# Two expert layers in which the second half of the tokens runs five weight chunks behind the first

**Profiler page.** One profiled execution on the slowest core, in us unless ns is written; L12 is line 12 of the kernel. 1 busy time (PEld: TensorE's weight loads), 2 busy tenths in 40 slices (PEclk: granted clock), 3 DMA queues, 4 the chain that ended last, 5 costly groups with the idle time before them and its releaser, 6 DMA issues. The chain is left out here.

```text
span 1245.6 us, 17544 instructions
## 1 busy us (share of the span) xinstructions
PE 1045.7 (84%) x5964; PEld 829.7 (67%) x5964; DVE 830.6 (67%) x1279; ACT 600.6 (48%) x1183; POOL 367.1 (29%) x495
## 2 busy tenths in 40 slices
PE   4999459999999995599999975577767738999998
PEld 2787348888888885378888855344444526888886
DVE  3699865666566655476665686788888554666665
ACT  3222046655566554334334345588888433434442
POOL 0122024422234311022222253266665302222221
PEclk8999679999999998699999997799999868999999
DMA  3000010010000001134334400299999503443441
GB/s 120 13 10 0 1 62 35 1 34 34 34 34 28 6 9 56 53 95 127 113 108 126 122 22 1 57 181 178 182 189 181 117 32 116 126 124 105 119 126 51
DMA packets 156210, 97.36 MB, mean 78 GB/s; under 512 B 138625, under 2 KB 140289, under 8 KB 155905
## 3 DMA queue, kind: packets, MB, share of 16 engines
q1 hardware_dynamic: 156160, 96.75, 30.0%
HBM read 61.85 MB, written 1.31 MB: 51 GB/s over the span
## 5 line engine op out<-in xcount | busy, mean ns | idle before, releaser
L1950 DVE TENSOR_REDUCE qa_top<-qa_s 128x1 f32<-128x1024 f32 x128 | 151.5, 1219 | 24.8 <-PE qa_s L1886 23.5
L1975 ACT ACTIVATE qa_e<-qa_s,qa_shift,qa_sq 128x1024 int16<-128x1024 f32 x128 | 153.1, 1203 | 24.3 <-POOL qa_shift L1856 23.0
L1322 POOL TENSOR_TENSOR rb_moe_w<-rb_moe_raw,rb_moe_w 128x896 fp32r<-128x896 f32 x25 | 54.0, 2160 | 199.4 <-ACT rb_moe_w L1318 199.4
L1886 PE MATMUL qa_s<-qa_k_parts,hid 128*128 128x512 bf16 x256 | 79.9, 397 | 35.2 <-ACT qa_e L1975 19.6
L1322 POOL TENSOR_TENSOR tb_moe_w<-tb_moe_raw,tb_moe_w 128x896 fp32r<-128x896 f32 x24 | 50.8, 2117 | 180.2 <-ACT tb_moe_w L1318 180.2
L923 PE MATMUL ca_proj<-fT,ca_w 128*128 128x512 f32 x384 | 99.6, 407 | 3.2 <-DVE ca_w L1033 3.2
L1413 PE MATMUL rb_moe_acc<-rb_moe_a,rb_moe_w 128*128 128x512 f32 x300 | 80.2, 403 | 9.9 <-DVE rb_moe_a L1444 9.9
L1455 DVE TENSOR_TENSOR tb_moe_routed<-tb_moe_route_rows,tb_moe_gated 128x512 f32<-128x512 f32 x48 | 58.0, 1209 | 44.6 <-ACT tb_moe_gated L1393 44.6
L1455 DVE TENSOR_TENSOR rb_moe_routed<-rb_moe_route_rows,rb_moe_gated 128x512 f32<-128x512 f32 x50 | 57.6, 1152 | 43.6 <-ACT rb_moe_gated L1393 43.5
L837 POOL TENSOR_TENSOR ca_e<-ca_e,ca_inv 128x128 f32<-128x128 f32 x64 | 25.7, 402 | 204.2 <-DVE ca_inv L1088 204.1
L1424 PE MATMUL rb_moe_ps_g<-fT,rb_moe_w 128*128 128x512 f32 x300 | 80.7, 405 | 4.9 <-PEq L1171 4.9
(11 more groups left out here) (315 smaller groups left out, 2357.9 us busy)
## 6 DMA issues: line engine op xcount, KB each, us to landing
rb_moe_raw<-in_rb_moe_w SPq DMA_DIRECT2D x25, 448.0 KB, 4.4
tb_moe_raw<-in_tb_moe_w SPq DMA_DIRECT2D x24, 448.0 KB, 4.5
rb_moe_route_rows<-rb_moe_routes SPq DMA_DIRECT2D x26, 256.0 KB, 3.8
ca_raw<-in_ca_w SPq DMA_DIRECT2D x8, 768.0 KB, 4.3
tb_moe_route_rows<-tb_moe_routes SPq DMA_DIRECT2D x16, 384.0 KB, 3.7
tb_moe_route_rows<-tb_moe_routes SPq DMA_DIRECT2D x16, 256.0 KB, 4.0
ca_raw_o<-in_ca_wo SPq DMA_DIRECT2D x8, 256.0 KB, 2.7
tb_moe_route_rows<-tb_moe_routes SPq DMA_DIRECT2D x16, 128.0 KB, 3.2
```

The lines of the kernel that those rows point to most:

```text
L1322: self.c.nc.gpsimd.tensor_tensor(self.w[k][1][:], self.raw[k][:], f32(self.w[k][0][:]), ALU.subtract).then_inc(self.w_lo, 1)
L1886: ins = nc.tensor.matmul(ps_s[i % 3][:, half * HALF:(half + 1) * HALF], a.q_now[t % 2][:, h, :], a.k_parts[:, h // 2, half * HALF:(half + ...
L1950: nc.vector.tensor_reduce(top[:, i % 4:i % 4 + 1], ps_s[i % 3][:], AX.X, ALU.max, negate=True).then_inc(top_done, 1)
L1975: nc.scalar.activation(e[i % n_e][:], ps_s[i % 3][:], ACT.Exp, bias=shift[:, i % 4:i % 4 + 1], scale=a.sq[:, t, h:h + 1], accum_out=total[ ...
```

**Old kernel.**

- median of 3 runs: 1245.62 us (1244.97 to 1247.07)
- the profiled execution: 1247.33 us, span 1245.6 us
- PE busy, of the span: 1045.7 us (84%)
- DVE busy: 830.6 us (67%)
- ACT busy: 600.6 us (48%)
- POOL busy: 367.1 us (29%)
- granted TensorE clock, mean: 0.933 of full speed

**Reference program.**

```python
x = x + xattn0(layernorm(x), ctx)              # before the region of the change
# layer 0
hid  = h + causal_attention(rmsnorm(h))        # h = layernorm(x)
x2   = rmsnorm(hid)
probs = softmax(x2 @ gate_w.T);  top 4 of 16, renormalised -> wfull
routed = sum_e wfull[:, e] * ((silu(x2 @ Wg_e) * (x2 @ Wu_e)) @ Wd_e)   # 16 experts of 176 rows
shared = (silu(x2 @ Sg) * (x2 @ Su)) @ Sd                               # 352 rows, no routing
x = x + hid + routed + shared
# layer 1
q = fq_sym(layernorm(x) @ Wq + bq);  k, v = fq_sym(ctx @ Wkv + bkv)     # 8-bit steps, 16 heads of 16
x = x + fq_unsigned(softmax(q k^T)) v @ Wp + bp
probs = softmax(layernorm(x) @ gate.T);  top 8 of 32, cut where the cumulated share passes 0.8
x = x + sum_e combine[:, e] * ((silu(y @ Wg_e) * (y @ Wu_e)) @ Wd_e)    # 32 experts of 96 rows
```

**Change tried.** The functions `route`, `ExpertWeights`, `experts`, `routed_block`, `quantise`, `project_out`, `threshold_block` and `add_feature_major` are replaced by `Experts`, `Route`, `Turnover` (norm and transposes of one half) and two functions, `routed_layer` and `threshold_layer`, each of which is one block. The order of the work is a list of steps (chunk, half): half A begins alone and half B follows five chunks behind, so each layer has the same 50 and 48 steps as before. The weights stay in a ring of 8 slots (11 in the second layer). Norm, transposes, routing and addition are done for one half at a time and stand between steps; in the first layer the three chunks without routing come first, and the rounding of keys and values, their transposes, the splits of the projection's weights and half A's query projection stand between steps too. SiLU(gate) is multiplied with up first and with the routing row afterwards. The down product of a step runs two steps behind (`late_tails(1)`), in the second layer from the seventh step on, two to a step until it has caught up (`late_tails(6)`). Adding the projection's bias to `x` moves from `project_out` into the attention.

```diff
-def route(c, name, n_experts, top_k, expert_weights, threshold=None, shared=False):
-class ExpertWeights:
-def experts(c, name, n_chunks, weights, meanwhile=None, pool_last=None):
-def routed_block(c, keys_values):
-def quantise(c, a, keys_values):
-def project_out(c, a):
-def threshold_block(c, out):
+class Experts:
+    LEAD = 5
+        for s in range(n + self.LEAD):
+            if s < n:
+                self.steps.append((s, A))
+            if s >= self.LEAD:
+                self.steps.append((s - self.LEAD, B_))
...
+        self.w_lo.wait(pe, p + 1)                      # gate_up(pe, i), step i = (p, h)
+        if i >= 2:
+            self.silu_done.wait(pe, i - 1)
+        products(self.ps_g[i % 2][:], 0).then_inc(self.gate_done.sem, 1)
+        if i >= 1:
+            self.m_done.wait(pe, i)
+        products(self.ps_u[:], 1).then_inc(self.up_done.sem, 1)
...
+    def on_scalar(self, act, i):
+        self.silu(act, i)
+        for j in self.tails[i]:
+            self.take_hi(act, j)
+        self.splits_at(act, i)
+
+    def on_vector(self, dve, i):
+        for j in self.tails[i - 1] if i else ():
+            self.take_lo(dve, j)
+        self.multiply(dve, i)
+        for j in self.tails[i]:
+            self.multiply_routes(dve, j)
+
+    def on_tensor(self, pe, i):
+        self.gate_up(pe, i)
+        self.downs_after(pe, i)
...
+def late_tails(hold):
+            while i >= hold and j < i and len(now) < 2:
+                now.append(j)
+                j += 1
...
+def routed_layer(c, memory, to, kv):
+        keys_vector = {12 + 2 * n: n for n in range(10)}
+        keys_turned = {a_end - 13 + n: n for n in range(NPAIR)}
+        values_turned = {a_end: 0, a_end + 2: 1, a_end + 4: 2}
...
+            def _(pe):
+                for h in range(2):
+                    to.turn_tiles(pe, h, first_banks[h])
+                to.turn_back(pe, 0, kv.z_first[A], moe.acc[A])
+                to.wait_split(pe, 0)
+                route.logits(pe, A)
+                for i in range(N):
+                    if i == at[0, B_]:
+                        to.wait_split(pe, 1)
+                    moe.on_tensor(pe, i)
+                    if i == 0:
+                        to.turn_back(pe, 1, kv.z_first[B_], moe.acc[B_])
+                        route.turn_logits(pe, A)
+                    elif i == 2:
+                        route.turn_weights(pe, A)
+                    elif i == 4:
+                        to.wait_split(pe, 1)
+                        route.logits(pe, B_)
+                    elif i == 5:
+                        route.turn_logits(pe, B_)
+                    elif i == 8:
+                        route.turn_weights(pe, B_)
+                    elif i in keys_turned:
+                        kv.turn_keys(pe, keys_turned[i], x)
+                    elif i in values_turned:
+                        kv.turn_values(pe, values_turned[i], x)
+                    if i == a_end + 3:
+                        moe.summed.wait(pe, NC)
+                        to.turn_tiles(pe, A, moe.acc[A])
+                    elif i == a_end + 5:
+                        to.turn_back(pe, 2, kv.z[A], moe.acc[A])
+                to.wait_split(pe, 2)
+                kv.project_q(pe, A, moe.acc[A])
+                for j in moe.tails[N - 1]:
+                    moe.down(pe, j)
+                for n in range(3, NT):
+                    kv.turn_values(pe, n, x)
+                moe.summed.wait(pe, 2 * NC)
+                to.turn_tiles(pe, B_, moe.acc[B_])
+                kv.turn_queries(pe, A, moe.acc[A])
+                to.turn_back(pe, 3, kv.z[B_], moe.acc[B_])
+                to.wait_split(pe, 3)
+                kv.project_q(pe, B_, moe.acc[B_])
+                kv.turn_queries(pe, B_, moe.acc[B_])
...
+def threshold_layer(c, memory, to, kv, out):
+        moe = Experts(c, ctx, "tb_moe", memory, list(range(L1_CHUNKS)), spans_of([96] * 32, L1_CHUNKS), n_shared=0,
+                      first_slot=8, tails=late_tails(6), n_m=9, n_a=4, more_slots=3)
...
+                project_out(A)
+                project_out(B_)
+                to.turn_back(pe, 4, z[A], moe.acc[A])
+                to.wait_split(pe, 4)
+                for i in range(N):
+                    if i == at[0, B_]:
+                        to.wait_split(pe, 5)
+                    moe.on_tensor(pe, i)
+                    if i == 0:
+                        to.turn_back(pe, 5, z[B_], moe.acc[B_])
+                        route.logits(pe, A)
...
@@ attend, in the GpSimd program
+                    if h == LAG_V + 6:
+                        nc.gpsimd.tensor_tensor(c.x[:, t, :], c.x[:, t, :], a.bias_p[:], ALU.add)
```

More of the change, by code:

```diff
@@ L652, in _ @@
                         tile_work(pool, t)
[L655 to L696, removed]
 NH, DH, QHD = 16, 128, 192
@@ L1109 @@
 L1_CHUNKS = 32 * 96 // P
[L1110 to L1121, removed]
+WCOLS = 2 * NC * P + D
+TH = NT // 2
+A, B_ = 0, 1
 def spans_of(sizes, n_chunks):
@@ new lines, in tiles_of, with cols_of, root_on_scalar, root_on_vector @@
+def tiles_of(h):
+    return slice(h * TH, (h + 1) * TH)
+def cols_of(h):
+    return slice(h * HALF, (h + 1) * HALF)
+def root_on_scalar(act, c, n, h):
+    act.wait_ge(c.root_asked, n)
+    c.nc.scalar.activation(c.stat[:, 1, tiles_of(h)], c.stat[:, 0, tiles_of(h)], ACT.Sqrt).then_inc(c.root_done, 1)
+def root_on_vector(dve, c, step, n, h, out):
+    nc = c.nc
+    dve.wait_ge(c.root_done, n)
+    value, r, u = (c.stat[:, k, tiles_of(h)] for k in (0, 1, 3))
+    step.after(nc.vector.reciprocal(r, r))
+    step.after(nc.vector.tensor_tensor(u, r, r, ALU.mult))
+    step.after(nc.vector.tensor_tensor(u, u, value, ALU.mult))
+    step.after(nc.vector.tensor_scalar(u, u, -0.5, 1.5, ALU.mult, ALU.add))
+    return nc.vector.tensor_tensor(out, r, u, ALU.mult)
@@ new lines, with __init__, wait, counted @@
+class Counted:
+    def __init__(self, sem, base):
+        self.sem, self.base = sem, base
+    def wait(self, engine, n):
+        engine.wait_ge(self.sem, self.base + n)
+class ExpertMemory:
+    SLOTS = 8
+    def __init__(self, c):
+        self.raw = [c.sb(f"moe_raw{k}", [P, WCOLS]) for k in range(2)]
+        with ExitStack() as weights:
+            self.slots = [c.sb(f"moe_slot{k}", [P, 2, WCOLS], F32R, ctx=weights) for k in range(self.SLOTS)]
+        self.v_slots = [c.sb(f"moe_v{k}", [P, 4 * WCOLS], F16) for k in range(self.SLOTS)]
+        self.sems, self.counts = {}, {}
+    def counted(self, c, name, last):
+        if name not in self.sems:
+            self.sems[name], self.counts[name] = c.sem("moe_" + name), 0
+        self.counts[name] += last
+        return Counted(self.sems[name], self.counts[name] - last)
@@ new lines, in on_vector, with key_part, round_v @@
+            nc.vector.tensor_scalar(self.v_cols[:], self.v_ints, 127.0, -127.0, ALU.min,
+                                    ALU.max).then_inc(self.v_ready, 1)
+    def key_part(self, act, part):
+        act.wait_ge(self.rest_ready, part + 1)
+        self.c.nc.scalar.activation(rows(self.rows, part), self.rest, ACT.Copy).then_inc(self.part_done, 1)
+    def round_v(self, act):
+        act.wait_ge(self.inv_v_ready, 1)
+        for ch in range(NC):
+            self.c.nc.scalar.activation(self.v_ints[:, ch, :], self.c.vf[:, ch, :], ACT.Copy,
+                                        scale=self.inv_v[:, ch:ch + 1]).then_inc(self.v_rounded, 1)
@@ new lines, in pair_rows, with turn_keys @@
+    def pair_rows(self, n, t):
+        return self.rows[:, t, 2 * n:2 * n + 2].rearrange("p h s d -> p (h s d)")
+    def turn_keys(self, pe, n, bank):
+        if n == 0:
+            pe.wait_ge(self.zeroed, 1)
+            pe.wait_ge(self.part_done, 3)
+        else:
+            pe.wait_ge(self.k_taken, n)
+        ps = bank[:].bitcast(BF16)
+        for t in range(NT):
+            ins = self.c.nc.tensor.transpose(ps[:, t * P:(t + 1) * P], self.pair_rows(n, t), self.c.ident_bf[:])
+        ins.then_inc(self.k_turned, 1)
@@ new lines, in quantise_q @@
+    def quantise_q(self, dve, step, h, banks):
+        nc = self.c.nc
+        qf = self.c.kf[:].rearrange("p t (h d) -> p (t h) d", d=HD)
+        sq = self.sq[:].rearrange("p t h -> p (t h)")
+        factor = HD ** -0.5
+        some = slice(h * TH * H, (h + 1) * TH * H)
+        for j in range(2):
+            dve.wait_ge(self.q_done, 2 * h + j + 1)
+            r0 = (h * TH + 2 * j) * H
+            dst = qf[:, r0:r0 + 2 * H, :].rearrange("p (t h) d -> p t (h d)", t=2)
+            ins = nc.vector.tensor_tensor(dst, banks[j][:].rearrange("p (t n) -> p t n", t=2),
+                                          self.bias_q[:].unsqueeze(1).to_broadcast([P, 2, D]), ALU.add)
+        step.after(ins)
+        step.after(nc.vector.tensor_reduce(sq[:, some], qf[:, some], AX.X, ALU.max, apply_absolute_value=True))
+        step.after(nc.vector.tensor_scalar(sq[:, some], sq[:, some], factor / 127.0, 1e-8, ALU.mult, ALU.max))
```

(62 more changed lines are left out.)

1261 lines of the change are left out of this document (738 added, 523 removed).

**After the run.** New time over old: 0.9759, so faster.

| | before | after |
|---|---|---|
| median | 1246.17 us (4 runs, 1244.97 to 1247.07) | 1216.78 us (4 runs, 1212.75 to 1217.97) |
| span of the profiled run | 1245.6 us | 1216.0 us |
| ratio of after to before | | 0.9759, 95% interval 0.9733 to 0.9785 |
| VectorE busy | 830.6 us | 770.1 us |
| mean granted clock of TensorE | 0.933 | 0.941 |

The kernel is 29.4 us faster, of which 48 were forecast; the time lies 0.8 us above the range. Positions and lengths are in us. The last column is the prediction's term; its 6 us for early waits are split evenly between the two layers.

What follows compares the result with a forecast made beforehand. TensorE was taken to bound the kernel while experts run, a serial chain through all engines the rest around them. 73 us saved less 25 paid gave about 48 us: 1197 us, range 1183 to 1216.

Steps and rivals of the forecast that it cites:

- 6 us for early waits: Inside the experts: early steps wait for routing rows or run at the low clock, a few microseconds, say 6 us paid.
- 73 us saved: Serial chains: 20 us ahead of the first experts, 23 behind them, 27 ahead of the second, 3 at the last addition.
- 25 us paid back inside the experts: TensorE's transposes, logits and half A's query projection between steps, some 14 and 5 us, plus 6 us for early steps.
- Ahead of the experts: First layer: about 18 of 38 us remain, 20 saved; second: routing and its 4.89 us closing block go, 27 saved.
- the end of the program: The last addition, after the second experts, is half as long: 3 us saved.
- VectorE has room: Expert steps: 147.5 us busy in 220 leaves about 1.3 us per step; some 30 us moved work fits over 50 steps.
- its way to end slower: VectorE or GpSimd delay each up product by half a microsecond or more over 98 steps: 1260 us; slower given 0.03.
- the later down product returns perhaps half of 10 us: First experts: the 220 us stretch held 10 us above its steps' 210; the down product two steps late returns perhaps half.
- 14, 5 and 6 us paid: TensorE's added work between steps, some 14 us in the first layer and 5 in the second; early steps, say 6.
- Halves the chain: Serial chains around the experts, 38, 54 and 43 us, are halved, and one half's runs under the other's experts.
- Behind the first experts: About 31 of 54 us remain for half B, 23 saved; the 7.61 us rounding wait is the largest thing that halves.

**Why the prediction was right in direction and wrong in size.**

The forecast was 1197 us, 48 us below before: 73 us saved on the serial chains between TensorE's stages, 25 us paid back inside the experts. The kernel takes 1216.78 us, 29.4 us below before. Of what is missing, 13.6 us lie in the second experts, 11.6 behind the first and 3.8 in the attention; the first experts came out 6.6 us better than forecast, and the other stretches together 4 us better.

**Main cause of the gain.** Norm, routing and quantising stood as serial chains between the products; each now has only one half in TensorE's way, and most of the block ends between them are gone. In the trace the stretch ahead of the first experts falls from 40.9 to 20.6 us, that ahead of the second from 43.4 to 13.7 us and that behind the first from 47.9 to 36.5 us: 61 us together. Two runs share this out. With half A's turnaround put back behind the last step of the first layer, and nothing else changed, that stretch is 48.4 us again and the kernel takes 1223.59 us (ratio to before 0.9832 against 0.9759): the overlap at the end of the layer carries that stretch's whole gain. (In that kernel the two halves' chains stand one behind the other, so its 48.4 us also hold what two half chains in a row cost over one.) With half B's norm and half A's routing put back ahead of the first step of both layers the kernel takes 1221.58 us (0.9810): of the 23.3 us by which the steps start earlier only 5.7 survive in the profile. Even so the stretches ahead of the steps stay 10.4 and 16.2 us shorter than before (30.5 against 40.9 us, 27.1 against 43.4 us), without that overlap: of the routing only half A's is in TensorE's way there, and one block stands in place of several. How much each of these two gives was not tried.

**Ahead of the experts: right.** 20 and 27 us were forecast saved and 20.2 and 29.6 us were. For the end of the program 3 us were forecast and 2.6 measured.

**The step that failed most: "VectorE has room", and a few microseconds for early waits.** The prediction took VectorE's load in the first expert layer, 147.5 us busy in 220 (which leaves 1.45 us per step, not the 1.3 it states), and concluded that the moved work, some 30 us, fits over 50 steps; the second layer had no reckoning of its own. Its sum had 8 us paid in the second experts, 5 of TensorE's own work and 3 of early waits and low clock. They pay 21.6 us. The mean holds once the start is over, where TensorE is busy in 169.5 of 170.0 us. But the cut of the routing stands in VectorE's program between two multiplications that TensorE needs, and TensorE has one bank for the up product. For half A VectorE is away 7.8 us and TensorE waits 6.09; what it waits for is half A's routing weights, which stand next in its own program, and the multiplication that frees the bank comes right behind them. For half B VectorE is away 4.9 us and TensorE waits 4.93 for the low part that comes behind the cut. With the cut alone left out in the second layer that stage takes 212.7 in place of 226.6 us and the kernel 1203.19 us (ratio 0.9661). This is shown for the second layer. That 212.7 us is 7.7 above before, near the 8 of the forecast, does not confirm the two parts of the 8: of waits on VectorE 0.2 us are left in the first 49 us, and what makes up the rest was not taken apart. In the first layer the early waits are 3.42 and 1.16 us in the trace. So early waits come to 4.6 and 11.0 us, where 6 were set aside in both layers together for waits and the low clock; what the first layer paid less than forecast, 10.4 us in place of 17, makes up for about half of the 13.6 us missed in the second. The prediction did name VectorE's fixed order of operations, as its way to end slower, but as half a microsecond in each of 98 steps; it came as two long waits.

**A term left out of the sum.** The prediction says that the later down product returns perhaps half of 10 us, and then adds up 14, 5 and 6 us paid without it. With that return its own numbers give 53 us saved, further from the 29.4 measured.

**"Halves the chain" was wrong for small operations.** Before, the cut took 6.4 us for 8 tiles (1018.43 to 1024.86, VectorE's timeline):

```profile
1018.43 0.22 DVE L1255 TENSOR_REDUCE tb_route_red<-tb_route_top 128x8 f32<-128x64 f32 x1
1018.69 0.17 DVE L1256 TENSOR_SCALAR tb_route_red<-tb_route_red 128x8 f32<-128x8 f32 x1
...
1024.44 0.42 DVE L1276 TENSOR_TENSOR tb_route_weights<-tb_route_probs,tb_route_red 128x256 f32<-128x256 f32 x1
```

For 4 tiles it takes 4.9 us when GpSimd is quiet, 77% of it, and it is paid twice. Its scalar operations and reciprocals on 4 columns per partition take 0.17 to 0.18 us, and those on 8 took 0.17 to 0.20. The Trainium skill, page "VectorE: DVE Perf Modes", section "The TRN2 errata", states a fixed cost per instruction from SBUF, and (N+151)/0.96 ns for a float32 `tensor_tensor` add of N elements. The trace agrees: 0.19 us at 32 columns, where the estimate by that formula is 0.191.

**GpSimd's splits made half A's cut 3 us longer.** Two operations on 4 and 32 columns took 1.79 and 1.53 us while GpSimd split two chunks. With GpSimd quiet there they took 0.17 and 0.19 us and TensorE waited 3.22 us in place of 6.09. The forecast had no such term. The Trainium skill, page "SBUF — State Buffer", section "Who interferes with whom", has it as an exclusive lock: a VectorE operation in a two-port mode contends with GpSimd, one with two inputs from SBUF contends with a GpSimd operation that reads SBUF, and whichever is first holds the shared ports for its whole instruction. The trace agrees: the second operation ends at 1001.65 us, 0.04 us behind the splits. The reciprocal between the two took 0.18 us under the same splits.

**Behind the first experts: 23 us forecast, 11.4 found.** The prediction held that the whole chain halves, and most of all TensorE's wait of 7.61 us on the rounding of the queries. Cut at TensorE's instructions, only its third part halves:

| part of the stretch behind the first experts, us | before | after | half B's chain put first |
|---|---|---|---|
| to the transposes behind the norm | 13.3 | 15.3 | 9.7 |
| to the query projection | 5.4 | 3.4 | 5.9 |
| projection and rounding, to the query transposes | 20.3 | 10.6 | 8.6 |
| query transposes and the block's end, to the first scores | 8.9 | 7.1 | 7.5 |
| sum | 47.9 | 36.5 | 31.8 |

The first part grew because five value transposes and half A's query transposes stand inside half B's chain (put behind half B's turn, they lengthen the second part instead, to 5.9 us). With half B's chain put first on TensorE, ScalarE and VectorE the stretch is 4.7 us shorter in the profile, 2.0 of it in the query projection, which ran at a higher clock (24 matmuls in 3.09 us in place of 5.13; between the steps they take 3.00). The whole time, 1214.61 us and a ratio of 0.9759, does not resolve this. The wait on the rounding went from 7.61 us only to 5.47, since 7.61 was not its length: before, 14.4 us lay between the projection and the query transposes, with key and value transposes under the first 6.8, and now nothing stands under the 5.5 us of one half. Some of the third part's gain is luck, as the prediction had no such term: 6 of its 20.3 us before were one VectorE operation on 64 columns that took 6.18 us while GpSimd filled a tile, and 0.20 us for the other half; that the fill caused it is read from the two timelines, no run tried it. With half B first the stretch still lies 6.8 us over the 25 us that a saving of 23 would have left, at a granted clock of 0.76 where it was 0.75 before, so the clock explains little of that; how the rest shares out was not tried.

**The attention was taken as unchanged and is longer by 3.8 us.** Eight additions of 0.73 us on GpSimd moved into it. With them put back the attention takes 193.0 us, against 192.8 before and 194.2 to 196.8 in six kernels that have them inside. That kernel's whole time, 1217.56 us with a ratio of 0.9792, shows no gain, so what the additions cost the program is not settled. Nor is the way they act: TensorE's waits for queries placed by GpSimd are 13.4 us with them inside and 13.3 with them put back.

**What to carry to other kernels.**

Moving serial work between the steps of a busy loop pays when the engine that does it can be away for the whole of that work without the next product waiting; compare the longest uninterrupted piece with the slack until the next product, and not only the engine's mean load. Here a run of 26 small operations kept VectorE away for 7.8 and for 4.9 us, TensorE waited 6.09 and 4.93 us of that, and 14 us of the 30 saved ahead of that layer went back. Halving the data brought a VectorE operation on 256 columns from 0.42 to 0.29 us, and the arithmetic on 8 to 64 columns from 0.17 to 0.23 us to 0.17 to 0.19 us on half of them. So a chain of small operations is a candidate for being done once for both halves, or for being cut into pieces over several steps; neither was tried here. Placed away from the other engine's splits it was 3 us shorter.

A wait is not the length of the work behind it: before counting on half of it, look for what the waiting engine did under the first part of that work, and whether that stays there.

**What the runs showed of the hardware that was not expected.**

- A VectorE operation on 4 columns took 1.79 us and one on 32 columns 1.53 us while GpSimd split chunks, and 0.17 and 0.19 us when it was quiet; a reciprocal in between was not held up (0.18 us). In the kernel before one on 64 columns took 6.18 us, ending at 777.54 us, 0.05 us behind a fill by GpSimd of 7.78 us, and 0.20 us beside none.
- A wait costs TensorE more than its own length. Behind the one of 6.09 us six matmuls took 2.69 us in place of 1.56. The granted clock of the 10 us around it (1000 to 1010) is 0.66, a mix of the two levels of 1.2 and 2.4 GHz, and 1.00 in the 10 us on either side:

```profile
990.00:1000.00 10.00, 9.76 (x44) 7.16 (x42) 6.03 (x16) 7.56 (x11) 4.52 (x4) 1.00 0.25 79
1000.00:1010.00 10.00, 4.16 (x15) 3.26 (x16) 5.81 (x25) 1.34 (x3) 1.61 (x1) 0.66 0.28 87
1010.00:1020.00 10.00, 10.00 (x46) 7.39 (x45) 4.68 (x14) 6.20 (x9) 3.69 (x2) 1.00 0.34 105
```

- The attention, in which GpSimd is busy for 113.2 of 196.7 us, took 1.2 to 3.8 us longer with 5.8 us of extra GpSimd work in it, and had a lower clock, 0.90 to 0.93 against 0.96.
